# Filling the packed head regions pair by pair, with the row of maxima issued by SyncE

### What is the reference?

```python
q = split_heads(jnp.einsum('bsd,kd->bsk', x, q_proj_weight))
k = split_heads(jnp.einsum('bsd,kd->bsk', x, k_proj_weight))
v = split_heads(jnp.einsum('bsd,kd->bsk', x, v_proj_weight))
scores = jnp.einsum('bhtc,bhkc->bhtk', q, k) * head_size ** -0.5
scores = jnp.where(causal, scores, -jnp.inf)
out = jnp.einsum('bhtk,bhkc->bhtc', jax.nn.softmax(scores, axis=-1), v)
return jnp.einsum('bsv,dv->bsd', out.transpose(0, 2, 1, 3).reshape(B, S, d_k), o_proj_weight)
```

### What was edited?

Each of the eight pairs of heads has its own semaphore, and its six transfers are one fill, issued in each of the eight steps of the body; before, twelve transfers of two pairs were issued in every second step. TensorE waits for the semaphore of each pair. The transfer of the row of maxima is issued by SyncE, at the head of a step, and no longer by ScalarE right behind its write of `mrow`; in SyncE's order of step p come the row of pair p - 1, the store or the loads if the step has any, and then the fill of one pair.

```diff
-    PACKED = HEADS4 * 3 * 16
+    PACKED = 2 * 3 * 16
...
-            def fill(bt, G):
-                c = G // 2
+            def fill(bt, q):
+                c = q // 4
 
-                since(e, s["st_ready"], 40 * (bt - 1) + 10 * G + 10)
+                since(e, s["st_ready"], 40 * (bt - 1) + 5 * q + 5)
...
-                for i in range(HEADS4):
-                    hd, hh = head(2 * G + i % 2, i // 2), HEADS4 * (G % 2) + i
+                for gi in range(2):
+                    i = q % 2 + 2 * gi
+                    hd, hh = head(q, gi), HEADS4 * (q // 2 % 2) + i
...
-                        e.dma_start(dst, src[:, planes]).then_inc(s[f"packed{G}"], 16)
+                        e.dma_start(dst, src[:, planes]).then_inc(s[f"packed{q}"], 16)
+
+            def maxima_row(bb, part):
+                e.wait_ge(s["mrow_done"], 8 * bb + part + 1)
+                row = pack[MAX_ROW:MAX_ROW + 1, 0, 2 * part:2 * part + 2, :]
+                e.dma_start(row.bitcast(F32).rearrange("o g (t q) -> o (g t) q", q=P),
+                            mrow[:, part % 2, :].bitcast(F32)).then_inc(s[f"maxima_in{part % 2}"], 16)
 
             def body(b, par, half_b):
                 if valid(b + 2, n):
                     norm.load(e, b + 2)
                 for p in range(8):
+                    bb, part = (b, p - 1) if p else (b - 1, 7)
+                    if valid(bb, n):
+                        maxima_row(bb, part)
                     if p == 1 and valid(b - 2, n):
                         store(b - 2)
...
-                    if p % 2 == 0:
-                        bt, G = (b + 1, p // 2 - 2) if p >= 4 else (b, p // 2 + 2)
-                        if valid(bt, n):
-                            fill(bt, G)
+                    bt, q = (b + 1, p - 4) if p >= 4 else (b, p + 4)
+                    if valid(bt, n):
+                        fill(bt, q)
...
-                                row = pack[MAX_ROW:MAX_ROW + 1, 0, 2 * part:2 * part + 2, :]
-                                e.wait_ge(s["mrow_done"], 8 * bb + part + 1)
-                                e.dma_start(row.bitcast(F32).rearrange("o g (t q) -> o (g t) q", q=P),
-                                            mrow[:, part % 2, :].bitcast(F32)).then_inc(s[f"maxima_in{part % 2}"], 16)
...
-                                    for G in (part, part + 1):
-                                        since(e, s[f"packed{G}"], PACKED * bb)
+                                    for pair in range(2 * part, 2 * part + 4):
+                                        since(e, s[f"packed{pair}"], PACKED * bb)
...
-                if p % 2 == 0 and u == 0:
-                    e.wait_ge(s[f"packed{p // 2}"], PACKED * (b + 1))
+                if u == 0:
+                    e.wait_ge(s[f"packed{p}"], PACKED * (b + 1))
```

More of the change, by code:

```diff
@@ L324, in softmax_phase @@
     gen = [m.ps(f"gen{i}") for i in range(2)]
-    names = """ones_set xres_loaded gate_loaded packed0 packed1 packed2 packed3
+    names = """ones_set xres_loaded gate_loaded packed0 packed1 packed2 packed3 packed4 packed5 packed6 packed7
         maxima_in0 maxima_in1 stored qk_ready v_ready nat_ready st_ready mT_ready pv_ready nrm_ready aT_ready
@@ L409, in store @@
                 e.dma_start(x_out[b], xres).then_inc(s["stored"], 16)
-            def fill(bt, G):
-                c = G // 2
-                since(e, s["st_ready"], 40 * (bt - 1) + 10 * G + 10)
+            def fill(bt, q):
+                c = q // 4
+                since(e, s["st_ready"], 40 * (bt - 1) + 5 * q + 5)
                 e.sem_inc(s["filling"], 1)
                 if isinstance(bt, int) and bt == 0:
-                    e.wait_ge(s["pads_set"], 2 * (G + 1))
+                    e.wait_ge(s["pads_set"], 2 * (q // 2 + 1))
                 e.wait_ge(s["qk_lo_done"], 4 * bt + 2 * c + 2)
-                for i in range(HEADS4):
-                    hd, hh = head(2 * G + i % 2, i // 2), HEADS4 * (G % 2) + i
+                for gi in range(2):
+                    i = q % 2 + 2 * gi
+                    hd, hh = head(q, gi), HEADS4 * (q // 2 % 2) + i
                     src = split[HD * hh:HD * hh + HD, :, c, :].bitcast(F32)
```

### Where does the old version spend its time?

The page is one execution under the profiler, slowest core; times in us unless marked ns, Lnnn a source line. Parts: engine busy times, 40 slices in busy tenths (PEclk is TensorE's granted clock), DMA queues, the critical chain, the costliest instruction groups (busy, mean ns, idle before and its releaser), DMA issues. The chain is left out here.

```text
span 2047.4 us, 50084 instructions
## 1 busy us (share of the span) xinstructions
PE 1883.8 (92%) x16538; PEld 1525.3 (74%) x16538; DVE 1397.5 (68%) x4193; ACT 1067.3 (52%) x2005; POOL 544.4 (27%) x802
## 2 busy tenths in 40 slices
PE   7989998999999998999769999998799999999994
PEld 6876776666667676766559999997588888888883
DVE  5647787777778787877456666665576776767662
ACT  3535665665656565665433333332465756566652
POOL 0033222222222222222211111121224343434332
PEclk9998999999999999999879999999799999999997
DMA  8945444444444444444132111101202010111101
GB/s 215 244 122 99 85 97 94 93 92 87 95 88 97 89 93 89 94 83 95 34 134 81 53 41 41 41 31 46 79 26 69 35 66 34 49 50 33 57 25 44
DMA packets 72046, 159.81 MB, mean 78 GB/s; under 512 B 17870, under 2 KB 25511, under 8 KB 71079
## 3 DMA queue, kind: packets, MB, share of 16 engines
q1 hardware_dynamic: 69798, 156.82, 31.9%
q10 hardware_dynamic: 2048, 0.53, 0.1%
HBM read 79.10 MB, written 27.33 MB: 52 GB/s over the span
## 5 line engine op out<-in xcount | busy, mean ns | idle before, releaser
L595 DVE CUSTOM_DVE_ANT_0 soft_nat<-soft_nat,soft_neg_mask 128x512 f32<-128x512 f32 (+3 forms) x1024 | 479.7, 515 | 154.0 <-PE soft_nat L668 149.4
L522 ACT ACTIVATE soft_pT<-soft_st 128x512 f32<-128x512 f32 x640 | 375.2, 598 | 339.5 <-PE soft_st L683 337.5
L500 POOL TENSOR_SCALAR_AFFINE_SELECT soft_pT<-soft_pT 128x256 f32<-128x256 f32 (+1 forms) x384 | 177.0, 482 | 618.2 <-ACT soft_pT L522 578.3
L683 PE MATMUL soft_st<-soft_pack 97*128 97x512 f32 (+3 forms) x1024 | 294.9, 350 | 26.4 <-DMA soft_pack<-soft_mrow 24.4
L668 PE MATMUL soft_nat<-soft_pack 96*128 96x512 f32 (+3 forms) x1024 | 285.3, 340 | 21.4 <-issue 17.3
L668 PEld LDWEIGHTS soft_nat<-soft_pack 96*128 96x128 f32 x1024 | 177.6, 195 | 65.9 <-issue 41.1
L683 PEld LDWEIGHTS soft_st<-soft_pack 97*128 97x128 f32 x1024 | 168.3, 193 | 52.6 <-DMA soft_pack<-soft_mrow 43.5
L1698 ACT ACTIVATE ffn_g<-ffn_up 128x512 f32<-128x512 f32 x128 | 76.5, 597 | 219.3 <-PE ffn_up L1760 218.4
L699 PE MATMUL soft_pv<-soft_pT,soft_vaug 128*32 128x512 f32 (+3 forms) x2048 | 169.9, 451 | 1.5 <-ACT soft_oT L537 1.5
L1775 PE MATMUL ffn_down<-ffn_w_hi,ffn_g_lo 128*128 128x256 f32 x512 | 145.0, 283 | 0.0
L1775 PE MATMUL ffn_down<-ffn_w_lo,ffn_g_hi 128*128 128x256 f32 x512 | 144.9, 283 | 0.0
(11 more groups left out here) (245 smaller groups left out, 4268.3 us busy)
## 6 DMA issues: line engine op xcount, KB each, us to landing
soft_pack<-soft_split SPq DMA_DIRECT2D x768, 64.0 KB, 2.4
set_raw<-in_ab SPq DMA_DIRECT2D x64, 320.0 KB, 15.1
soft_ln_x<-in_x SPq DMA_DIRECT2D x16, 512.0 KB, 3.6
soft_late<-in_x SPq DMA_DIRECT2D x16, 512.0 KB, 3.8
x_after<-soft_late SPq DMA_DIRECT2D x16, 512.0 KB, 2.9
ffn_x<-x_after SPq DMA_DIRECT2D x16, 512.0 KB, 4.0
x_after<-ffn_x SPq DMA_DIRECT2D x16, 512.0 KB, 2.9
lin_ln_x<-x_after SPq DMA_DIRECT2D x16, 512.0 KB, 4.0
```

The source lines that it names most:

```text
L500: e.affine_select(out=part, in_=part, pattern=[[0, part.shape[1]], [1, P]], compare_op=ALU.is_ge, fill=0.0, base=0, channel_multiplier=-1) ...
L522: e.activation(dst, bank[:], ACT.Exp, scale=float(HD) ** -0.5).then_inc(s[f"exp{i}_done"], 1)
L595: mm = e.tensor_tensor_reduce(bank[:, at:at + keys], bank[:, at:at + keys], neg_mask[:, S - keys:S], 1.0, LOWEST, ALU.add, ALU.max, cols[: ...
L683: mm = e.matmul(bank[:, at:at + S - P * t], pack[0:rows, 1, hd, P * t:P * t + P], pack[0:rows, 0, hd, P * t:S], start=True, stop=True, ski ...
```

### What were the times without the change?

| | |
|---|---|
| time, median of 3 runs | 2049.96 us (2045.93 to 2056.82) |
| the profiled execution | 2049.12 us, its span 2047.4 us |
| TensorE matmul busy | 1883.8 us, 92% |
| TensorE weight load busy | 1525.3 us, 74% |
| VectorE busy | 1397.5 us, 68% |
| ScalarE busy | 1067.3 us, 52% |
| GpSimd busy | 544.4 us, 27% |
| fills of `pack` (L426) | 768 issues, 64.0 KB each, 2.4 us to landing |
| TensorE idle ahead of the transposed scores (L683) | 26.4 us, of it 24.4 us for the transfer of the row of maxima |

### What was predicted before the run?

The prediction took TensorE, its matmuls busy 92% of the span, to bound the first attention. It summed 2050 + 39 - 7 - 3 = 2079 us and took 2078 us, as VectorE gets a little ahead; range 2060 to 2096 us.

### What happened to the run time?

New time over old: 1.0302, so slower.

The changed kernel took 2111.18 us in the median (2108.89 to 2112.78) beside 2052.88 us for the kernel before: 1.0302 of its time, with an interval of 1.027 to 1.0335. The forecast was 2078 us.

What follows compares the result with a forecast made beforehand.

Steps and rivals of the forecast that it cites:

- The lateness of the row: Step 1, first attention: row of pair 1 leaves 2.8 us late behind store and six issues, in 14 elements: 39 us.
- The gains: First attention: 0.1 to 0.2 us less on 45 row waits, about 7 us, and 3 us once at the first pair.
- a stall was priced at its own length: At the row of pair 1, TensorE waits 2.8 us more in each of 14 elements, 39 us.
- the gain at the first pair: At the first pair: it waits for six transfers and not twelve, saving 3 us once.
- the lead of VectorE: In each stall VectorE gets a little ahead, so 2078 us was taken and not 2079.
- The rival: Step 1: last addition some 3 us earlier, store and fill out before the maxima; about 2028 us; faster by over 0.5%: 0.11.

### Why was the prediction wrong?

**The main cause, which was forecast.** The kernel became slower because SyncE, in one of its steps, waits for the last addition to a finished element, issues its store, then issues the six transfers that fill the next pair's regions, and only then the row of maxima that TensorE is about to need, that of the second pair of heads (pair 1). Before, ScalarE issued that row 0.03 us after writing it. In the changed kernel it left 2.8 to 3.0 us late in twelve of the elements and 3.8 and 4.3 us in the last two, and TensorE, which works in order, stood still for 3.5 to 4.9 us once in each of these 14, 53.2 us together. With the store moved behind the fill, and all else as changed, the kernel took 2054.98 us, 1.0028 of the time before instead of 1.0302. With the row given back to ScalarE alone it took 2048.71 us, 0.9992. With three transfers ahead of the row instead of six it took 2080.06 us, 1.0157.

**The lateness of the row: right in mechanism, a little small.** The prediction let this row leave 2.8 us late, behind the store and six issues, and priced 14 such rows at 39 us. The mechanism was right. TensorE waited 45.4 us more for these rows, 53.2 us instead of 7.8. Of the 6.4 us above 39, half is lateness (above all in the last two elements) and half the way of the row from its issue to its use, which the prediction took as unchanged and which grew from 2.09 to 2.34 us in the element shown.

**The gains: mostly absent.** The prediction took off 7 us for rows that travel without fills beside them. The waits for all other rows fell by 3.0 us, from 14.7 to 11.7, and nothing shows that quieter queues did it. The reading behind the gain was wrong for the row of pair 1: in the kernel before, SyncE issued no fill from 638.5 us until TensorE used that row at 648.02 us (the tenth element), so there was nothing to quieten. Filling pair by pair with the row on ScalarE put a fill beside it, and it then took 2.52 us from issue to use instead of 2.09. With the row on SyncE and the store behind the fill it took 2.1 us, as before, but the next row, that of pair 2, stood behind two loads and a fill, 1.42 us of waiting in one element, and TensorE waited 32.3 us for rows in all, against 22.5 us before. Another 3 us were taken off once, as the first pair of all waits for fewer transfers. Its natural scores began 0.3 us earlier (149.19 instead of 149.49 us), but its row of maxima then stood 4.3 us behind fills on SyncE, TensorE waited 2.32 us for it, and its transposed scores began 3.2 us later (164.48 instead of 161.31 us).

**The step that failed: a stall was priced at its own length.** The sum held nothing for TensorE's clock. In the changed kernel the granted clock went to 0.50, 1.2 GHz, at each of the 14 stalls, in most of them while TensorE stood still, and came back 3.9 to 6.5 us after it had started again; the same 16538 matmuls were busy 22.0 us longer, 1905.8 against 1883.8 us. With 14 superfluous matmuls put into each long stall, the row being as late as ever, the clock stayed at 2.4 GHz in 13 of 14 elements and the kernel took 2083.59 us, 1.0156 instead of 1.0302: about 30 us back by doing more work. The Trainium skill tells of this in "TensorE: Matmul & The Clock Gate", section "HAM oscillation — how this bites in real kernels": a matmul kernel whose TensorE waits for a transfer in every tile falls back to the lower clock there and starts each tile slow. The trace agrees, with 0.50 in the windows behind the late row. The page's remedy is to restructure the loop or to enlarge its matmuls so that TensorE stays at the higher clock; the run with the added matmuls reaches the same end in another way.

**The sum.** The spans differ by 63.6 us: 42.4 us of waiting for rows and 22.0 us of matmuls at the lower clock, the rest cancelling. The prediction had 39 - 7 - 3 - 1 = 28 us. Of the missing 36 us, 22 are the clock, 6.4 are late rows that cost more than 39 us, 4 are gains at the other rows that did not come, 3 the gain at the first pair and 1 the lead of VectorE, less about 1 us of the rest. The range ended at 2096 us because nothing in it allowed for a cost behind the stall. The rival, that the last addition would come early enough for store and fill to be out before the row, did not happen: the store went out 1.55 us before the row was written.

**What stays open.** Two more of the sixteen longest waits, of 2.10 and 2.01 us, were for rows that SyncE issued 0.03 us after their write; they took 4.0 and 3.8 us from issue to use, and why was not tried. Where the saving of 6.8 us in "issue" time and the longer waits of 5.9 us for VectorE come from was not tried.

### What carries over to other kernels?

When a transfer that an in-order engine is about to need is moved to a queue shared with others, write down that queue's order and look at what stands ahead of it: a wait for another engine followed by a batch of issues holds it for the whole batch, here 2.96 us, however short the transfer. Put what may block behind what is bulky and not urgent, and the urgent piece right behind that, or leave it with the engine that produces it. And price a standstill of TensorE at its length plus the slow stretch behind it: here 14 stalls cost 45 us more of waiting by themselves and 22 us by the clock, and keeping TensorE busy through them gave 30 us back.

### What did the runs show of the hardware?

- The clock does not go by the length of one stall alone. In the changed kernel it was 0.50 behind a standstill of 2.01 us; in the kernel with three transfers ahead of the row, instead of six, it went to 0.50 behind one stall of 1.51 us and stayed at 1.00 behind one of 1.56 us. Nor does it always fall during the stall: behind one of 3.76 us in the changed kernel the first matmul still took 0.50 us, as at 2.4 GHz, and the windows showed 0.73 and then 0.50 in the four microseconds that followed.
- In the changed kernel's timeline an issue from SyncE took 0.34 to 0.36 us for a 512 KB store or load, but 0.64 us for each 64 KB fill (3.83 us for six) and 0.71 us for the 4 KB row: the number of bytes did not set the issue time.
